# Graph attention with a residual norm: the probability tile is turned by VectorE and a DRAM scratch alone

## The diff under test

TensorE's transposes, the twelve transfers inside SBUF and ScalarE's diagonal copies go, except that TensorE still turns the last tile. VectorE turns all four pieces of 1024 keys in squares of 32 x 32. Each piece is written to a scratch in DRAM by one transfer of 512 KB, and four transfers of 128 KB read it back into the score tile, with the squares in their places. The splits run five slots and the products with the values six slots behind the scores (before three and four). The mask tile has one buffer, loaded in two halves, in place of two. The term of the own node is left in PSUM, in two banks, and the global and own terms are joined by GpSimd and VectorE ahead of the values.

```diff
-        turned = sb("turned", [P, QUADS, HALVES, HALF * SUB, B], F32)
+        turned = sb("turned", [P, PIECES, QUADS, RUN], F32)
...
+        spare = nc.dram_tensor("spare", (2, PIECES, P, QUADS * RUN), F32, kind="Internal").ap()
+        spare_rows = spare.rearrange("k s (a i) (b r) -> k s b i a r", a=QUADS, b=QUADS)
...
-                for shift in range(1, QUADS):
-                    for a in range(QUADS):
-                        b = (a + shift) % QUADS
-                        sp.dma_start(squares(par)[b * B:(b + 1) * B, :, a],
-                                     turned[a * B:(a + 1) * B, b]).then_inc(moved[par], 16)
+            def put_out(i, par, piece):
+                sp.wait_ge(turned_ready, PIECES * (2 * i + par) + piece + 1)
+                sp.dma_start(spare[par, piece], turned[:, piece].rearrange("p b r -> p (b r)")
+                             ).then_inc(written[piece], 16)
+            def take_back(i, par, piece):
+                sp.wait_ge(written[piece], 16 * (2 * i + par + 1))
+                for b in range(QUADS):
+                    sp.dma_start(squares(par)[b * B:(b + 1) * B, piece],
+                                 spare_rows[par, piece, b]).then_inc(moved[piece], 16)
...
+                if turns:
+                    put_out(pi, ppar, 0)
+                    put_out(pi, ppar, 1)
+                    take_back(pi, ppar, 0)
+                    put_out(pi, ppar, 2)
+                    take_back(pi, ppar, 1)
+                    put_out(pi, ppar, 3)
+                    take_back(pi, ppar, 2)
+                next_adj(i, par, 0)
...
+                if turns:
+                    take_back(pi, ppar, 3)
+                next_adj(i, par, 1)
...
+            def shared_part(i, par):
...
+                gp.tensor_scalar(by_gv[:], gv[:], parts[par][:, PIECES:PIECES + 1], None,
+                                 ALU.mult).then_inc(gv_scaled, 1)
+                gp.tensor_scalar(by_bev[:], bev_all[:], parts[par][:, PIECES + 1:PIECES + 2], None,
+                                 ALU.mult).then_inc(bev_scaled, 1)
...
+                gp.tensor_tensor(by_gv[:], by_gv[:], by_bev[:], ALU.add).then_inc(shared_ready, 1)
...
-                ti, tpar = back(i, par, 1 if j >= 3 else 2)
-                if exists(ti) and (j - 3) % BLOCKS < stayed(ti, tpar):
-                    transpose_weights(ti, tpar, (j - 3) % BLOCKS)
+                ti, tpar, g = behind(i, par, j, SPLIT_LAG)
+                if exists(ti) and is_last(ti, tpar):
+                    transpose_weights(ti, tpar, g)
...
-            def keep(i, par):
-                act.wait_ge(turned_ready, MOVED_PIECES * (2 * i + par + 1))
-                for a in range(QUADS):
-                    rows = slice(a * B, (a + 1) * B)
-                    act.activation(squares(par)[rows, :, a], turned[rows, a], ACT.Copy).then_inc(kept, 1)
...
+            def own_part(i, par):
+                dve.wait_ge(shared_ready, t + 1)
+                dve.scalar_tensor_tensor(own[:], ps[:, E_BANK[par], 0:D], parts[par][:, PIECES + 1:PIECES + 2],
+                                         by_gv[:], ALU.mult, ALU.add).then_inc(own_ready, 1)
+            def turn_squares(i, par, piece):
+                dve.wait_ge(exp_ready, PIECES * t + piece + 1)
+                at_least(dve, written[piece], 16 * t)
+                dve.transpose(turned[:, piece].rearrange("p b (k q) -> p k b q", q=B),
+                              score[par][:, piece_keys(piece)].rearrange(
+                                  "p (k b q) -> p k b q", b=QUADS, q=B)).then_inc(turned_ready, 1)
...
+                if exists(pi) and not is_last(pi, ppar) and j < PIECES:
+                    turn_squares(pi, ppar, j)
```

More of the change, by code:

```diff
@@ L25 @@
 QUADS = P // B
[L26 to L30, removed]
-HALVES = 2
-HALF = MOVED // HALVES
-MOVES = 16 * QUADS * (QUADS - 1)
+HALVES = 2
+HALF = PIECES // HALVES
+RUN = N // PIECES // QUADS
+MOVES = 16 * QUADS
+SPLIT_LAG = 5
+VALUE_LAG = 6
 SCALE = D ** -0.5
@@ L37 @@
 EPS = 1.0e-5
-S_BANK, T_BANK, O_BANK, M_BANK, E_BANK = 0, 2, 4, 6, 7
+S_BANK, T_BANK, O_BANK, M_BANK = 0, 0, 4, 6
+E_BANK = (3, 7)
 def back(i, par, n):
@@ L65, in is_last, with behind @@
     return isinstance(i, int) and (i, par) == (PAIRS - 1, 1)
[L68 to L82, removed]
+def behind(i, par, j, lag):
+    return back(i, par, 1 if j >= lag else 2) + ((j - lag) % BLOCKS,)
 def keep_apart(engine):
@@ L119, in gnn_resnorm @@
         we_lo = sb("we_lo", [P, C, D + 2], F32R)
-        bev_all = sb("bev_all", [P, D + 2], F32)
+        bev_all = sb("bev_all", [P, D], F32)
         gv = sb("gv", [P, D], F32)
-        minus_half = sb("minus_half", [P, 1], F32)
-        adj_in = [sb("adj_in0", [P, N], U8)]
+        small = sb("small", [P, 16], F32)
+        neg_max = [small[:, k:k + 1] for k in range(2)]
+        den, rden = small[:, 2:3], small[:, 3:4]
+        mean_var = small[:, 4:6]
+        var_eps, rstd = small[:, 6:7], small[:, 7:8]
+        stats = small[:, 8:14]
+        minus_half = small[:, 15:16]
+        adj_in = sb("adj_in", [P, N], U8)
         m_in = sb("m_in", [P, 2, D], F32)
@@ L151, in gnn_resnorm @@
         score = [sb(f"score{k}", [P, N], F32) for k in range(2)]
-        ev = [sb(f"ev{k}", [P, D + 2 + BLOCKS], F32) for k in range(2)]
-        neg_max = [sb(f"neg_max{k}", [P, 1], F32) for k in range(2)]
+        tops = [sb(f"tops{k}", [P, 2 + BLOCKS], F32) for k in range(2)]
         parts = [sb(f"parts{k}", [P, PIECES + 2], F32) for k in range(2)]
[L155 to L161, removed]
+        own = sb("own", [P, D], F32)
+        by_gv = sb("by_gv", [P, D], F32)
+        by_bev = sb("by_bev", [P, D], F32)
         acc = sb("acc", [P, D], F32)
@@ L201, in gnn_resnorm @@
         turned_ready = sem("turned_ready")
-        moved = [sem(f"moved{k}") for k in range(2)]
-        kept = sem("kept")
+        written = [sem(f"written{p}") for p in range(PIECES)]
+        moved = [sem(f"moved{p}") for p in range(PIECES)]
         t_ready = sem("t_ready")
@@ L214, in gnn_resnorm @@
         rden_ready = sem("rden_ready")
-        gv_added = sem("gv_added")
+        gv_scaled = sem("gv_scaled")
+        bev_scaled = sem("bev_scaled")
+        shared_ready = sem("shared_ready")
+        own_ready = sem("own_ready")
+        o_added = sem("o_added")
         o_used = sem("o_used")
-        ev_used = sem("ev_used")
         res_ready = sem("res_ready")
@@ L241, in squares, with half, transposed @@
         def squares(par):
[L244 to L249, removed]
+            return score[par][:].rearrange("p (s a r) -> p s a r", s=PIECES, a=QUADS)
+        def half(h):
+            return slice(h * HALF, (h + 1) * HALF)
+        def transposed(par, g, by_pe):
+            if by_pe:
                 return by_squares(ps[:, T_BANK + g % 2, :])
-            half, n = divmod(g - STAYED, HALF)
-            return squares(par)[:, half, :, n * SUB:(n + 1) * SUB, :]
+            piece, n = divmod(g, BLOCKS // PIECES)
+            runs = squares(par)[:, piece].rearrange("p a (k q) -> p a k q", q=B)
+            return runs[:, :, n * SUB:(n + 1) * SUB, :]
         def by_squares(flat):
@@ new lines, in _ @@
+            for h in range(HALVES):
+                load_adj(0, h)
+            def put_out(i, par, piece):
[7 more added lines that the diff above has]
+                                 spare_rows[par, piece, b]).then_inc(moved[piece], 16)
@@ L294, in tile, with next_adj @@
+            def next_adj(i, par, h):
+                t = 2 * i + par
+                if exists(i) and (par == 0 or exists(i + 1)):
+                    sp.wait_ge(bias_ready, PIECES * t + HALF * (h + 1))
+                    keep_apart(sp)
+                    load_adj(t + 1, h)
             def tile(i, par):
                 t = 2 * i + par
[L296 to L304, removed]
@@ L305, in tile @@
-                if exists(vi):
-                    if isinstance(i, int) and t == 1:
-                        sp.wait_ge(prep_dve, PREP_DVE)
[L308 to L313, removed]
@@ L315, in _ @@
-            for i in range(1):
+                pi, ppar = back(i, par, 1)
+                fi, fpar = back(i, par, 2)
+                oi, opar = back(i, par, 3)
+                turns = exists(pi) and not is_last(pi, ppar)
+                if turns:
[6 more added lines that the diff above has]
+                    take_back(pi, ppar, 2)
@@ new lines, in tile @@
+                next_adj(i, par, 0)
+                if exists(fi):
+                    if isinstance(i, int) and t == 2:
+                        sp.wait_ge(prep_dve, PREP_DVE)
+                    at_least(sp, fin_used, t - 2)
+                    sp.dma_start(fin_in[:, 0, :], m_tiles[t - 2]).then_inc(fin_loaded, 16)
+                    sp.dma_start(fin_in[:, 1, :], x_tiles[t - 2]).then_inc(fin_loaded, 16)
+                if turns:
+                    take_back(pi, ppar, 3)
+                next_adj(i, par, 1)
@@ L316, in _ @@
```

(227 more changed lines are left out.)

66 lines of the change are left out of this document (15 added, 51 removed).

## The program it belongs to

```python
lQ, lK, lV = masked_x @ Wlq, x @ Wlk, x @ Wlv + blv
gQ, gK, gV = masked_x @ Wgq, mean(x) @ Wgk, mean(x) @ Wgv + bgv
es, eV = masked_x @ Wes, masked_x @ Wev + bev
local = where(adj, lQ @ lK.T * scale, -1e9)          # 4096 x 4096
top = max(max(local, axis=1), gQ @ gK.T * scale, es)
le, ge, ee = exp(local - top), exp(gQ @ gK.T * scale - top), exp(es - top)
den = sum(le) + ge + ee
res = le / den @ lV + ge / den * gV + ee / den * eV
out = layernorm(x + maximum(res, masked_x))
```

## The kernel as it stood

| | before |
|---|---|
| time, median of 3 runs | 859.45 us (858.65 to 859.89) |
| span of the profiled execution | 857.9 us |
| TensorE (PE) busy | 841.6 us, 98% |
| VectorE (DVE) busy | 644.8 us, 75% |
| ScalarE (ACT) busy | 432.5 us, 50% |
| GpSimd (POOL) busy | 169.2 us, 20% |
| chain that ended last | PE 95%, of it the transposes at L528 3% |
| bytes moved by DMA | 76.77 MB, mean 89 GB/s |

### One profiled run, no edit

One profiled execution on the slowest core, in us unless ns is written; L12 is line 12 of the kernel. 1 busy time (PEld: TensorE's weight loads), 2 busy tenths in 40 slices (PEclk: granted clock), 3 DMA queues, 4 the chain that ended last, 5 costly groups with the idle time before them and its releaser, 6 DMA issues.

```text
span 857.9 us, 14934 instructions
## 1 busy us (share of the span) xinstructions
PE 841.6 (98%) x4512; PEld 716.9 (84%) x4512; DVE 644.8 (75%) x1359; ACT 432.5 (50%) x717; POOL 169.2 (20%) x200
## 2 busy tenths in 40 slices
PE   7999899999999999999999999999999999999996
PEld 5997788888888888888888888888888888888885
DVE  4777677777887777777887777777877777778765
ACT  2542545555554445555554445555544455555542
POOL 0004021222211221221212221221212211222200
PEclk9999999999999999999999999999999999999998
DMA  7211343332323343332323333432324343432220
GB/s 215 75 47 62 93 105 99 98 98 72 92 76 96 98 104 98 98 97 66 91 77 102 98 104 89 107 84 74 92 76 109 98 104 86 110 76 76 58 56 25
DMA packets 59391, 76.77 MB, mean 89 GB/s; under 512 B 8816, under 2 KB 55280, under 8 KB 59376
## 3 DMA queue, kind: packets, MB, share of 16 engines
q1 hardware_dynamic: 59376, 76.58, 33.8%
HBM read 35.78 MB, written 4.19 MB: 47 GB/s over the span
## 4 chain that ended last, share of the span: by engine, by line
PE 95%; DMA 1%; SPq 1%; DVE 1%; ACT 0%; issue 0%; POOLq 0%; POOL 0%; DVEq 0%
PE ps L541 27%; PE ps L395 16%; PE ps L393 16%; PE ps L394 16%; PE ps L543 14%; PE ps L528 3%; DMA x_in<-in_x_dram 1%; SPq L291 1%; PE ps L429 1%; PE ps L411 1%; DVE turned L834 0%; ACT score L630 0%; DMA score<-turned 0%; DVE pt_lo L841 0%; ACT pt_hi L649 0%
## 5 line engine op out<-in xcount | busy, mean ns | idle before, releaser
L541 PE MATMUL ps<-val,pt_hi 128*128 128x512 f32 x1024 | 377.2, 401 | 1.1 <-DVE pt_lo L841 1.1
L543 PE MATMUL ps<-val,pt_lo 128*128 128x256 f32 x1024 | 287.3, 281 | 0.0
L802 DVE CUSTOM_DVE_ANT_0 score<-ps,score 128x512 f32<-128x512 f32 x256 | 176.4, 690 | 107.3 <-PE ps L395 98.1
L649 ACT ACTIVATE pt_hi<-score 128x512 fp32r<-128x512 f32 x186 | 116.7, 628 | 249.5 <-PE ps L543 224.2
L541 PEld LDWEIGHTS ps<-val,pt_hi 128*128 128x128 f32 x1024 | 192.7, 188 | 44.2 <-DVE pt_lo L841 2.7
L352 POOL TENSOR_SCALAR score<-adj_in 128x1024 f32<-128x1024 uint8 x128 | 134.5, 1051 | 437.7 <-DVE pt_lo L841 236.6
L393 PE MATMUL ps<-kt_hi,mt_hi 128*128 128x512 f32 x512 | 203.9, 398 | 2.1 <-DVE ev L802 2.1
L395 PE MATMUL ps<-kt_hi,mt_lo 128*128 128x512 f32 x512 | 203.3, 397 | 0.0
L394 PE MATMUL ps<-kt_lo,mt_hi 128*128 128x512 f32 x512 | 201.7, 394 | 0.0
L543 PEld LDWEIGHTS ps<-val,pt_lo 128*128 128x128 f32 x1024 | 192.7, 188 | 7.6
L841 DVE TENSOR_TENSOR pt_lo<-score,pt_hi 128x512 fp32r<-128x512 f32 x186 | 126.8, 682 | 30.0 <-ACT pt_hi L649 29.7
(11 more groups left out here) (88 smaller groups left out, 618.9 us busy)
## 6 DMA issues: line engine op xcount, KB each, us to landing
score<-turned SPq DMA_DIRECT2D x372, 96.0 KB, 2.2
adj_in<-in_adj_dram SPq DMA_DIRECT2D x32, 512.0 KB, 3.4
m_in<-in_L_gnn_masked_x_dram SPq DMA_DIRECT2D x16, 256.0 KB, 3.5
x_in<-in_x_dram SPq DMA_DIRECT2D x8, 512.0 KB, 4.1
fin_in<-in_L_gnn_masked_x_dram SPq DMA_DIRECT2D x32, 128.0 KB, 2.1
fin_in<-in_x_dram SPq DMA_DIRECT2D x32, 128.0 KB, 2.1
out_dram<-y SPq DMA_DIRECT2D x32, 128.0 KB, 1.7
raw_wlq<-in_L_gnn_Wlq_dram SPq DMA_DIRECT2D x1, 256.0 KB, 2.9
```

What stands on the lines that cost most here:

```text
L541: pe.matmul(ps[:, O_BANK + par, :], pt_hi[g % 2][:, w], val[:, chunk, :], start=(chunk == 0), stop=False, skip_group_check=True)
L543: last = pe.matmul(ps[:, O_BANK + par, 0:D], pt_lo[g % 2][:, w], val[:, chunk, 0:D], start=False, stop=(chunk == N // P - 1), skip_group_c ...
L649: act.activation(by_squares(pt_hi[g % 2][:]), transposed(par, g, g < stayed(i, par)), ACT.Copy).then_inc(pt_hi_ready, 1)
L802: dve.tensor_tensor_reduce(mine, ps[:, S_BANK + j % 2, :], mine, 1.0, LOWEST, ALU.add, ALU.max, ev[par][:, D + 2 + j:D + 3 + j]).then_inc( ...
```

## On the chip

Change in run time: -2.9%.

The changed kernel takes 834.25 us (median of 4 runs, 832.91 to 835.26) against 859.07 us before (median of 4 runs, one more than the table of before has): a ratio of 0.9706 with a 95% interval of 0.9692 to 0.9720, or 24.8 us less. The profiled executions took 832.1 us and 857.9 us, 25.8 us apart.

What follows compares the result with a forecast made beforehand. The prediction took TensorE to bound the kernel: 859.45 us less 27.3 us for the removed transposes gives 832.2 us, plus about 3 us for stalls and the longer start lag, so 835 us, between 829 and 858 us.

Steps and rivals of the forecast that it cites:

- two groups of four transposes: On TensorE's chain in 31 of 32 tiles: removing them saves 31 x 2 x 0.44 = 27.3 us, tile 24.01 to 23.13 us.
- TensorE would still set the pace with less room: Steady tiles: VectorE rises from 18.5 to some 19.5 us of a 23.13 us tile, so TensorE remains the limit.
- the round trip through DRAM would fit: Each tile's scratch transfers: write and read about 3.4 us each, 7 to 8 us with issues, against over 11 us available.
- the share for them: DMA engines in each tile: 5.2 MB or 225 GB/s, a share of 0.86 scaled from 0.35 at 92 GB/s.
- The rival: DRAM round trip not sustained: at 200 GB/s a tile needs 26 us, end near 920 us; chance of slower 0.20.
- the pieces have four to five slots: From the turn of a piece to its first use the new order leaves four to five slots, over 11 us.
- About 3 us for stalls: Estimated addition for TensorE stalls caused by the order of work and for the longer lag at the start.

## Looking back

### Why the prediction was right, and where a term of it was off

The forecast was 835 us, in a range of 829 to 858 us; the measured time is 834.25 us. The main cause of the gain is the one forecast: TensorE sets the pace of every tile, and the change takes two groups of four transposes, 0.44 us a group, out of 31 tiles, 27.3 us. Two runs show it from both sides. With the same groups put back into the changed kernel, on a constant input and with nothing else undone, it took 861.01 us, 1.0007 times the kernel before. With the groups left out of the kernel before, and two blocks of each tile going to the values unturned in their place, it took 833.03 us. The pace says the same: 24.23 us a tile before, 23.35 us after, 0.88 us apart.

**That TensorE would still set the pace with less room: right.** VectorE was put at some 19.5 us of a 23.13 us tile; it was busy for 282.35 of 344.00 us, 0.82 x 23.35 = 19.2 us, while TensorE was busy for all 344.00 us. The 23.13 us are the shorter of two spacings (23.12 us measured); with the transposition of node rows that every second tile also holds, the mean is 23.35 us, and the mean before was 24.23 us and not the 24.01 us of the forecast. This does not touch the gain, which is the difference.

**That the round trip through DRAM would fit: right, and the room was under-rated.** The write was put at 3.4 us and took 3.5 us; the reads, also put at 3.4 us, took 3.8 us. The bytes were put at 225 GB/s and came to 225 GB/s, but the share for them was put at 0.86, by scaling the rate and share of the kernel before, and came to 0.75. The rival, that no more than 200 GB/s could be sustained, fell with the 225 GB/s. With every piece written twice the engines carried 313 GB/s, and the kernel still took 843.14 us, well below the kernel before. The step that failed is the scaling: 2.45 times the rate of before took 2.14 times its share, so the share of time in which the engines hold packets was not proportional to the bytes. Why is not shown; the shape of the transfers changed too. Scaling from the changed kernel's 0.75, where the transfers keep their shape, failed in the same way: it put the doubled write at a share of 1.05, and it measured 0.97; near 1 the share may be at a ceiling of its own, which no run separates. The Trainium skill, page "Perfetto Trace Analysis", section "Identifying the Most-Contended Engine", advises against occupancy for the DMA engines, since with 16 of them it misleads, and in favour of the utilization of HBM; this trace agrees that occupancy misleads, with 1.39 times the rate at 1.29 times the share.

**That the pieces have four to five slots (of 512 keys each) and so are not late: right, and TensorE needs less.** With the splits three slots and the products four slots behind the scores, instead of five and six, ScalarE waited for pieces 20 times in 400 us, 3.0 us at a time, TensorE in the steady stretch not at all, and the kernel took 837.67 us.

**About 3 us for stalls: mis-sized, and put in the wrong place.** They were expected from VectorE's order in the slots with a turn and from the longer lag at the start. In the steady stretch TensorE lost nothing. At the start it lost nothing against before either: tile 4 begins 151.40 - 145.93 = 5.47 us earlier, which is three tiles' transposes, 3 x 0.88 = 2.64 us, and two blocks of values of 1.4 us each that now come later. What was lost lies at the end. From the last three score products on, the changed kernel's windows (span, then busy us of TensorE, its weight loads, VectorE, ScalarE and GpSimd) are

```profile
797.15:832.10 34.95, 26.59 (x156) 22.33 (x154) 18.88 (x43) 12.35 (x22) 4.83 (x9) 0.95 0.08 27
```

and those of the kernel before

```profile
827.40:857.90 30.50, 23.49 (x140) 19.89 (x138) 16.13 (x36) 11.30 (x21) 2.60 (x6) 0.93 0.07 22
```

TensorE idles for 34.95 - 26.59 = 8.36 us there, against 30.50 - 23.49 = 7.01 us. The timeline of the changed kernel shows where most of the 1.35 us come from (idle before and its releaser in brackets):

```profile
799.29 1.14 ACT L664 ACTIVATE score<-score,small 128x1024 f32<-128x1024 f32 x1
...
800.43 0.61 ACT L675 ACTIVATE pt_hi<-score 128x512 fp32r<-128x512 f32 x1
...
801.08 0.91 DVE L864 TENSOR_TENSOR pt_lo<-score,pt_hi 128x512 fp32r<-128x512 f32 x1 [1.19 <-ACT pt_hi L675]
...
802.04 0.50 PE L574 MATMUL ps<-val,pt_hi 128*128 128x512 f32 x1 [1.22 <-DVE pt_lo L864]
```

In the kernel before, the same place reads

```profile
829.70 0.63 ACT L649 ACTIVATE pt_hi<-score 128x512 fp32r<-128x512 f32 x1 [2.17 <-PE ps L543]
...
830.42 1.14 ACT L630 ACTIVATE score<-score,neg_max 128x1024 f32<-128x1024 f32 x1
...
832.95 0.50 PE L541 MATMUL ps<-val,pt_hi 128*128 128x512 f32 x1 [0.18 <-DVE pt_lo L841]
```

There ScalarE made one more split ahead of the first exponential of the newest tile; in the changed kernel that split stands behind it. In the steady stretch this cost TensorE nothing; after the last scores it waits 1.22 us, where it waited 0.18 us before. The remaining 0.31 us are not located. So 27.3 us less 1.35 us are 25.9 us, and the profiled executions are 25.8 us apart. The medians are 24.8 us apart; the 1.0 us between the two is within the spread of the runs and is not located. The allowance of 3 us thus stood for a loss of another size in another place, and that the sum came within 1 us of the measured time is in that part luck.

### What to carry to other kernels

Where one engine is busy for the whole of the steady stretch, a change is worth what it takes out of that engine on the chain, times the tiles, and little else: sum it from the spacing of the chain, not from the busy time or the mean of the instructions. Work moved to a less busy engine and to transfers is free as long as its results come before the busy engine asks for them, and the place to look for that is the start of the first tile and the end of the last as much as the steady tile. Here it was free in the steady tiles and cost 1.35 us at the end. Don't scale the DMA engines' share with the bytes; when the room matters, add traffic that nobody reads and look at the pace, as the doubled write did here: 23.44 us a tile in place of 23.35 us.

### What the runs showed of the hardware

The profile's mean of one transpose is 272 ns before the change, but four in a row take 0.60 us in the timeline and add 0.44 us to the chain, 0.11 us each: they overlap. The Trainium skill, page "TensorE: Matmul & The Clock Gate", section "Part 4: PE-mode transpose", states about 275 ns for one of 128x128 in one kernel's context (for bf16); the row of 272 ns, here in float32, agrees with that as a duration. As an estimate from that page's figure, 248 transposes one after the other would have been 68 us; the chain lost 27.3 us and the profiled execution 25.8 us, and the measurement decides.

Sixteen DMA engines at a share of 0.97 moved 313 GB/s, mostly pieces written to DRAM and read back in runs of 1 KB, and the median time to landing of the reads rose only from 3.8 to 4.0 us.

TensorE's granted clock fell after it stood idle: with the shorter lag it was 1.00, at 2.4 GHz, in the 10 us before the 2.98 us in which TensorE stood still at the start; the 10 us that hold them show 0.66, a mix of that level and 1.2 GHz, and the next 10 us 1.00 again.
